# Attention inside a fused transformer layer: scores in four row groups, values in four column strips, a mask carried by the operands of the maxima, and a new order of the first two tiles

## What was changed

Six things change; their core is in the diff.

1. Scores of tiles 0 and 1: four heads' pairs are contracted over 32 rows each, in four row groups that write four banks, in place of products over 128 rows. The maxima are laid out for this (`nmr`), and their one-hot (`hot`) too.
2. Values of all tiles: each matmul of 128 output rows becomes four of 32 output rows (`strips`).
3. Maxima of tiles 2 and 3: half of the rows of the queries' operand hold the mask and half of the rows of `km` hold a one-hot, so the separate mask matmul falls away; each bank takes two matmuls of 256 columns. SyncE places mask and queries into `qm`.
4. The mask is no longer prepared by VectorE; ScalarE subtracts 1 and the factor sits in `both`. The mask's transfer is split in two, and `pack` rides with the keys' transfer.
5. The first tile: VectorE normalizes it, it is split in halves, and `batch_values` comes after the first scores. VectorE copies the values out.
6. The lists of all engines have a new order up to the first hidden bank; TensorE gets six more matmuls without a use of their result (`keep_warm`).

```diff
+            def place_mask():
+                sp.wait_ge(bT_hi, 2)
+                for side in range(SIDES):
+                    for u in range(PARTS, U):
+                        src = bT[0:SK, cols(u)].unsqueeze(1).to_broadcast([SK, KT, T])
+                        copy(qm[mask_rows(side), u - PARTS, side, :, :], src).then_inc(mask_in, DMA)
+            def place_queries(u):
+                qh_done.wait(sp, u)
+                for side in range(SIDES):
+                    copy(qm[side_rows(side), u - PARTS, side, :, :], qh[side_rows(side), :, :]).then_inc(qm_in.sem, DMA)
...
+            def mask_one_hot():
+                act.wait_ge(both_done, 1)
+                act.wait_ge(km_done, KT * NB)
+                for side in range(SIDES):
+                    r, h = mask_rows(side), side_heads(side)
+                    act.activation(km[r, NB - 1, :, h, :], both[r, 0, :].unsqueeze(1).unsqueeze(1).to_broadcast([SK, KT, SH, SK]),
+                                   ACT.Copy).then_inc(km_one, 1)
...
+                    if u >= PARTS:
...
+                        for side in range(SIDES):
+                            last = pe.matmul(out[:, side * T:(side + 1) * T], qm[:, u - PARTS, side, g, t * P:(t + 1) * P],
+                                             km[:, by_batch(u), g, side_heads(side), :].rearrange("p h k -> p (h k)"), start=True, stop=True)
+                        last.then_inc(smax_full.sem, 1)
+                        continue
...
-            def first_scores(u, *pairs):
-                for i in pairs:
-                    if i == 0:
-                        ql_done.wait(pe, u)
...
-                    for j in (2 * i, 2 * i + 1):
-                        g, heads = j // PT, slice(2 * (j % PT), 2 * (j % PT) + 2)
-                        out = fb[i][:, j % 2 * T:(j % 2 + 1) * T]
-                        k_hi, k_lo = (k[:, 0, g, heads, :].rearrange("p h k -> p (h k)") for k in (km, kml))
-                        pe.matmul(out, k_hi, qh[:, g, :], start=False, stop=False)
-                        pe.matmul(out, k_hi, ql[:, g, :], start=False, stop=False)
-                        pe.matmul(out, k_lo, qh[:, g, :], start=False, stop=False)
+            def first_scores(u, *groups):
+                for g in groups:
+                    ql_done.wait(pe, u, g)
...
+                    for keys, rows in ((km, qh), (km, ql), (kml, qh)):
+                        for r in range(PT):
+                            part = slice(r * PR, (r + 1) * PR)
+                            pe.matmul(fb[r][:, g * T:(g + 1) * T], keys[part, 0, g, 2 * r:2 * r + 2, :].rearrange("p h k -> p (h k)"),
+                                      rows[part, g, :], start=False, stop=False)
+            def first_maxima(u):
...
+                for g in range(KT):
+                    for r in range(PT):
+                        part = slice(r * PR, (r + 1) * PR)
+                        last = pe.matmul(fb[r][:, g * T:(g + 1) * T], hot[part, g, :, :].rearrange("p h k -> p (h k)"), mr[part, u, :],
+                                         start=False, stop=g == KT - 1)
...
+            def strips(a, j, t, v):
+                for q in range(PT):
+                    part = slice(q * PR, (q + 1) * PR)
+                    last = pe.matmul(sc[t][part, j * 2 * VW:(j + 1) * 2 * VW], pT[:, a % 2, j, t * P + q * PR:t * P + (q + 1) * PR],
+                                     v, start=True, stop=True)
+                return last
+            def first_values(a, *banks):
...
+                    pT_done.wait(pe, a, i)
+                    for t in range(NT):
+                        for j in (i, i + PT):
+                            last = strips(a, j, t, vv[:, 0, j, :, :].rearrange("p h v -> p (h v)"))
...
             queries(0, 0, 1)
+            keep_warm(my, 1)
+            first_scores_for_max()
             batch_values()
-            scores_for_max(0, 0, 1, 2, 3)
-            first_scores(0, 0, 1)
+            first_bias(0, 0, 1, 2, 3)
+            turn_x(1)
+            first_scores(0, 0)
             turn_max(0)
-            first_scores(0, 2)
-            first_maxima(0, 0, 1)
-            turn_x(1)
-            first_scores(0, 3)
-            first_maxima(0, 2, 3)
+            first_scores(0, 1)
+            first_maxima(0)
             queries(1, 0, 1)
-            first_values(0, 0, 0, 1, 2, 3)
-            scores_for_max(1, 0, 1)
+            first_values(0, 0, 1, 2, 3)
+            scores_for_max(1, 0, 1, 2, 3)
             turn_x(2)
-            scores_for_max(1, 2, 3)
-            first_values(0, 1, 0, 1, 2, 3)
+            keep_warm(my, 5)
+            first_bias(1, 0, 1, 2, 3)
+            turn_max(1)
+            turn_x1(0)
             first_scores(1, 0, 1)
-            turn_max(1)
-            first_scores(1, 2, 3)
-            first_maxima(1, 0, 1, 2, 3)
-            first_values(1, 0, 0, 1)
-            turn_x1(0)
-            queries(2, 0)
-            first_values(1, 0, 2, 3)
-            queries(2, 1)
-            first_values(1, 1, 0, 1)
+            first_maxima(1)
             gate(0, 0)
             gate(0, 1)
-            for i in range(0, FT, 2):
-                hidden_base(0, i)
+            hidden_base(0, 0)
+            hidden_base(0, 2)
+            queries(2, 0, 1)
             turn_lowrank(0)
-            first_values(1, 1, 2, 3)
+            hidden_base(0, 4)
+            first_values(1, 0, 1)
+            hidden_base(0, 6)
+            first_values(1, 2, 3)
             first_hidden(0)
...
+            def normalize_x():
+                rstd1.wait(dve, 0)
+                for t in range(NT):
+                    dve.tensor_scalar(xn[:, t, :], xt[:, 0, t, :], mv1[:, 0, t, 0:1], ri1[:, 0, t:t + 1], ALU.subtract, ALU.mult
+                                      ).then_inc(xn_done.sem, 1)
...
             statistics_x(0)
-            mask_bias(early_cols)
+            dve.memset(nmr[:, :, :, :, :], 0.0).then_inc(nmr_clear, 1)
+            normalize_x()
             queries_weight_low()
-            bias_low(0, early_cols)
-            split_x(0)
+            first_split_x()
             keys_low(0)
             keys_low(1)
+            bias_low(0)
             statistics_x(1)
             split_queries(0)
             maxima(0, 0, 1, 2, 3)
             for h in range(2):
                 dve.memset(vv[h * SK:(h + 1) * SK, :, :, h, HD], 1.0).then_inc(vone_done, 1)
+            values_out()
+            split_x(1)
             statistics_x(2)
-            split_x(1)
             split_queries(1)
-            mask_bias(later_cols)
-            maxima(1, 0, 1)
+            attended(0)
+            maxima(1, 0, 1, 2, 3)
             split_x(2)
-            maxima(1, 2, 3)
-            first_attended(0)
-            first_attended(1)
-            bias_low(1, later_cols)
             split_x1(0)
...
+            routing(0)
+            bias_low(1)
+            output_bias()
             split_queries(2)
-            routing(0)
             attended(1)
-            output_bias()
```

More of the change, by code:

```diff
@@ L56 @@
 PACK = C_GB + E
+SIDES = 2
+SH = HT // SIDES
 class Events:
@@ L109, in build @@
         kbd = sb("kbd", [P, NP, 2, SK], F32R)
-        hot = sb("hot", [P, H, SK], F32R)
+        hot = sb("hot", [P, KT, 2, SK], F32R)
+        own = sb("own", [P, 2 * KT])
         vv = sb("vv", [P, NB, NP, 2, VW])
@@ L187, in build @@
         stat1, aggr1, var1 = Events(sem("stat1"), NT), Events(sem("aggr1"), NT), Events(sem("var1"), 2)
-        rstd1, shift1 = Events(sem("rstd1")), Events(sem("shift1"))
+        rstd1, shift1 = Events(sem("rstd1")), Events(sem("shift1"), first=1)
         xn_done = Events(sem("xn_done"), NT)
-        xT_full, xh_done, xl_done = Events(sem("xT_full")), Events(sem("xh_done")), Events(sem("xl_done"))
+        xT_full, xh_done, xl_done = (Events(sem(n), KT) for n in ("xT_full", "xh_done", "xl_done"))
         q_full, qh_done, ql_done = Events(sem("q_full"), KT), Events(sem("qh_done"), KT), Events(sem("ql_done"), KT)
@@ L198, in build @@
         stat2, aggr2, x1b_done = (Events(sem(n), NT) for n in ("stat2", "aggr2", "x1b_done"))
-        var2, rstd2, shift2 = Events(sem("var2"), 2, first=1), Events(sem("rstd2"), first=1), Events(sem("shift2"), first=1)
-        first_var, first_rstd, first_shift = (sem(n) for n in ("first_var", "first_rstd", "first_shift"))
+        var2, rstd2, shift2 = Events(sem("var2"), 2), Events(sem("rstd2")), Events(sem("shift2"))
         x1n_done = Events(sem("x1n_done"), NT)
@@ L219, in smax_ps, with x_ps, q_ps @@
             return (fb[i] if u == 1 or u == 0 and i >= KT else sc[i % KT])[:, :]
+        def x_ps(n, k):
+            return fb[0][:, 0:T] if n == 0 and k == 1 else mx[:, k * T:(k + 1) * T]
+        def q_ps(n, g):
+            return fb[1][:, 0:T] if n == 0 and g == 1 else mx[:, g * T:(g + 1) * T]
         def by_batch(u):
@@ L225, in cols, with side_rows, mask_rows, side_heads @@
             return slice(u * T, (u + 1) * T) if t is None else slice(u * T + t * P, u * T + (t + 1) * P)
```

(133 more changed lines are left out.)

283 lines of the change are left out of this document (137 added, 146 removed).

## The computation

```python
# per batch: x [512, 256], ctx [64, 256], mask [512, 64]
q = split_heads(layernorm(x) @ Wq.T + bq)          # 16 heads of 16
k = split_heads(ctx @ Wk.T + bk)
v = split_heads(ctx @ Wv.T + bv)
scores = einsum('bhqd,bhkd->bhqk', q / 4, k) + ((1 - mask) * -10000.0)[:, None]
x = x + tanh(g_xattn) * merge_heads(softmax(scores) @ v)

z = layernorm(x)
top1 = argmax(z @ gate_W.T + gate_b)               # one of 8 experts, rank 4
base = z @ wi_W.T + wi_b                           # 256 -> 1024
lora = (z @ lora_A[top1].T) @ lora_B[top1].T
x = x + tanh(g_ffn) * (relu(base + lora) @ wo_W.T + wo_b)
```

## The kernel as it stood

| | |
|---|---|
| Median of 3 runs | 120.94 us (120.62 to 594.92) |
| The profiled execution: its own time | 120.83 us |
| Its span, slowest of 8 cores | 119.1 us (117.3 to 119.1) |
| Busy: TensorE, its weight loads | 111.1 us (93%), 103.8 us (87%) |
| Busy: VectorE, ScalarE, GpSimd | 62.3 us (52%), 53.1 us (45%), 40.7 us (34%) |
| TensorE busy in 22 to 30, 30 to 40, 40 to 48 us | 7.98, 9.21, 7.51 us |
| Mean granted TensorE clock in 8 to 16 us | 0.79 (1.00 in 16 to 100 us) |

### Profiler output for the unedited kernel

The page is one execution under the profiler, slowest core; times in us unless marked ns, Lnnn a source line. Parts: engine busy times, 40 slices in busy tenths (PEclk is TensorE's granted clock), DMA queues, the critical chain, the costliest instruction groups (busy, mean ns, idle before and its releaser), DMA issues.

```text
span 119.1 us, 2199 instructions; the slowest of 8 cores (117.3 to 119.1 us)
## 1 busy us (share of the span) xinstructions
PE 111.1 (93%) x827; PEld 103.8 (87%) x827; DVE 62.3 (52%) x181; ACT 53.1 (45%) x98; POOL 40.7 (34%) x80
## 2 busy tenths in 40 slices
PE   4958999999997999999999999999999998999991
PEld 3737879999987988889899999899999998899990
DVE  3318385249941397986813088766223915823311
ACT  7636285987187503473943222547522252024200
POOL 6524939219779990623500003500000152000000
PEclk9996799999999999999999999999999999999999
DMA  3999978200021144200100024411010000110011
GB/s 92 172 287 362 229 156 240 116 0 3 11 55 40 37 97 102 66 0 6 44 0 0 6 55 100 110 43 44 0 50 0 0 0 24 29 44 0 0 44 44
DMA packets 5964, 8.06 MB, mean 68 GB/s; under 512 B 1055, under 2 KB 4512, under 8 KB 5826
## 3 DMA queue, kind: packets, MB, share of 16 engines
q1 hardware_dynamic: 5954, 7.93, 25.0%
HBM read 4.91 MB, written 1.05 MB: 50 GB/s over the span
## 4 chain that ended last, share of the span: by engine, by line
PE 64%; DVE 15%; ACT 6%; DMA 6%; issue 3%; POOL 2%; SPq 1%; ACTq 0%; POOLq 0%; DVEq 0%
DMA bt<-maskT 6%; PE fb L823 5%; PE fb L796 5%; PE fb L825 5%; PE fb L824 5%; PE fb L797 5%; PE fb L798 5%; PE sc L747 4%; PE sc L736 3%; PE fb L805 3%; PE mx L632 2%; PE sc L657 2%; PE sc L659 2%; DVE sc L1010 2%; PE mx L633 2%
## 5 line engine op out<-in xcount | busy, mean ns | idle before, releaser
L1075 DVE SCALAR_TENSOR_TENSOR hl<-fb,hh 128x512 fp32r<-128x512 f32 x16 | 11.0, 686 | 16.2 <-ACT hh L523 16.2
L823 PE MATMUL fb<-wo,hh 128*128 128x256 f32 x64 | 18.7, 292 | 0.4 <-DVE hl L1075 0.4
L523 ACT ACTIVATE hh<-fb 128x512 fp32r<-128x512 f32 x16 | 9.5, 596 | 20.6 <-PE fb L805 20.6
L796 PE MATMUL fb<-x1h,wi 128*128 128x256 f32 x64 | 18.5, 288 | 0.0
L825 PE MATMUL fb<-wo,hl 128*128 128x256 f32 x64 | 18.0, 281 | 0.0
L824 PE MATMUL fb<-wo,hh 128*128 128x256 f32 x64 | 18.0, 281 | 0.0
L797 PE MATMUL fb<-x1l,wi 128*128 128x256 f32 x64 | 18.0, 281 | 0.0
L798 PE MATMUL fb<-x1h,wi 128*128 128x256 f32 x64 | 17.9, 280 | 0.0
L343 POOL TENSOR_TENSOR ve<-mv,eps 128x2 f32<-128x2 f32 x3 | 0.6, 200 | 36.5 <-DVE mv L1038 36.5
L823 PEld LDWEIGHTS fb<-wo,hh 128*128 128x128 f32 x64 | 12.0, 188 | 0.8 <-DVE hl L1075 0.6
L824 PEld LDWEIGHTS fb<-wo,hh 128*128 128x128 f32 x64 | 12.1, 189 | 0.1
(11 more groups left out here) (146 smaller groups left out, 272.1 us busy)
## 6 DMA issues: line engine op xcount, KB each, us to landing
xt<-x SPq DMA_DIRECT2D x4, 256.0 KB, 8.5
wi_raw<-wiT SPq DMA_DIRECT2D x2, 512.0 KB, 8.7
wo_raw<-woT SPq DMA_DIRECT2D x1, 1024.0 KB, 14.8
qs<-qh SPq DMA_DIRECT2D x16, 64.0 KB, 2.0
y<-x SPq DMA_DIRECT2D x8, 128.0 KB, 1.7
qs<-ql SPq DMA_DIRECT2D x8, 64.0 KB, 2.0
lb_raw<-lowT SPq DMA_DIRECT2D x1, 392.0 KB
kb_raw<-kbundle SPq DMA_DIRECT2D x1, 384.0 KB, 6.9
```

The source lines that it names most:

```text
L523: act.activation(hh[:, 2 * i:2 * i + 2, :], pairs_of(fb[i]), ACT.Relu).then_inc(hh_done.sem, 1)
L796: pe.matmul(out, wi[:, 0, k, c], x1h[:, f % 2, k, :], start=k == 0, stop=False)
L823: pe.matmul(o, hh[:, i, c], wo[:, i, 0, :], start=i == 0, stop=False)
L1075: dve.scalar_tensor_tensor(hl[:, 2 * i:2 * i + 2, :], pairs_of(fb[i]), 0.0, hh[:, 2 * i:2 * i + 2, :].bitcast(F32), ALU.max, ALU.subtract) ...
```

## On the chip

Change in run time: -8.3%.

The changed kernel takes 110.89 us (median of 3 runs, 110.15 to 111.17) where the kernel before took 120.94: a ratio of 0.917, with a 95% interval of 0.906 to 0.928. It is faster by 8%. The prediction was 113, with 109 to 117.5 as its range. Some executions fall into a slower state, with the cores of one die longer at a lower clock; they, and the one of 594.92 us of the kernel before, are left out of all comparisons.

A forecast was written before the change was run, and what follows sets the result against it. The prediction took TensorE to bound the kernel from about 48 us on. From 120.9 us it took 8.0 for the earlier feed-forward part, added 3.6 back, took 1.8 (mask) and 1.5 (strips): 113.2, said as 113; range 109 to 117.5 us.

The forecast's parts named there:

- TensorE as the bound from 48 us on: From about 48 us TensorE bounds the kernel: in 60 to 80 us busy for all 20.00 us, 0.12 us an instruction.
- Tile 0's feed-forward part 8 us earlier: Tile 0's transposes for its feed-forward part, at 37.03 us before, were expected about 8 us earlier.
- start and order: Before tile 0's transposes: values' projection off the path 1.5 us, mask 0.5, VectorE taking tile 0's values first 4.
- 3.6 back for work moved behind: Work now following tile 0's transposes: half of tile 1's values 1.7 us, its scores 1.3, half of tile 2's queries 0.6.
- The strips, 1.5 us: Values in column strips: quarter-column loads but four times as many; only 1.5 us off some 10 over three tiles.
- Row groups, 2 us: Tile 0's scores and maxima, 3.8 us: four row groups running together take half off, 2 us.
- The mask matmuls, 1.8 us: In the full stretch, eight mask matmuls' worth of 0.23 us falls away: 1.8 us off.
- The rivals, 124 and 117 us: 124 us: row groups and strips don't overlap, shape switches drain the array; about 117: only the new order pays. No chances given.

## Review

### Why the prediction was right, and where it missed

**The main cause.** The kernel was bound by TensorE nearly throughout (busy 93% of its span), and the change took work away from it: matmuls that use a part of the array now run beside each other. The values' column strips are the largest part. With the values whole again in the changed kernel it took 116.5 us in place of 110.9; by the mean span of the cores that is 5.4 us of the whole gain of 9.7, and it is by this span that the parts are given here. A tile's values took 3.4 us before and 1.4 us in strips. With the scores of tiles 0 and 1 contracted over all 128 rows again the kernel took 112.6 us (1.8 us), and with the mask of tiles 2 and 3 in its own matmuls 111.7 us (0.7 us, less certain). With all three undone, so that only the new order, the new start and the moved work were left, it took 119.1 us, 1.5 us below the kernel before.

**TensorE as the bound from 48 us on: right.** In 60 to 80 us it is busy for 19.77 of 20 us after the change, 20.00 before.

**Tile 0's feed-forward part 8 us earlier: three quarters of it as a position, less as a gain.** Its transposes moved from 35.4 to 29.3 us (medians of the cores), by 6.1. VectorE, which used to start on tile 0's values 4 us after they were there, now takes them as they end. The prediction counted 6 us of the 8 for start and order, and 3.6 back for work moved behind, 2.4 net. Two terms of the 3.6 were misread: only a quarter of tile 1's values (0.85 us, not 1.7) stood ahead of the transposes, and tile 2's queries (0.6) stood behind them already. The order and the start alone gave 1.5. How much of that is the start stays open: the run with the mask ahead of the first split again moved the first scores by under 1 us, and tile 0's values came no later than in the changed kernel.

**The strips, 1.5 us: the step that failed.** "I count only 1.5 off" over three tiles' values was a term of the sum sized far too small: undoing the strips in the changed kernel cost 5.4 us. Four times as many instructions don't cost four times the slots: 64 recorded ones pass in 0.70 us, 0.011 us each, where whole ones stood 0.107 us apart, and the mean weight load went from 191 to 109 ns. The prediction had the 1.71 us of half a tile's whole matmuls before it, and did not ask how short a slot can get. What sets the slot is not separated: the weight loads stand as close as the matmuls in both forms (16 whole ones in 1.87 us, 64 of strips in 0.65), and both the columns of a load and the number that run beside each other changed at once. The Trainium skill, "TensorE: Matmul & The Clock Gate", section "Step-by-step: what each phase is for", says that the time of a weight load goes by the number of columns; the 109 against 191 ns agree in direction, but not in proportion to 32 against 128 columns. The Trainium skill, "TensorEngine Tiling (Array Packing)", section "Instruction Overhead", says that each matmul on trn2 has an overhead of some 60 cycles. This kernel's strips stand 26 cycles apart (worked out from 0.011 us at the full clock of 2.4 GHz), so such an overhead is no floor for matmuls that use different columns of the array.

**The strips pay more in the changed kernel.** This was not in the prediction. Put alone into the kernel before, the strips gave 3.3 us, in the changed kernel 5.4. In the old order VectorE began on tile 0's values only at 27.8 us, behind maxima of tile 1 (23.6 in the new order), and TensorE waited 2.0 us for tile 1's exponentials. That the order makes the difference is a reading of these waits: the two kernels differ in the row groups and the mask as well, and no run has the strips with the new order alone.

**Row groups, 2 us: right in size, in part by luck.** The prediction took half off the scores of tile 0 and counted tile 1's, at 1.3 us, only as moved. In fact a dozen products went from 1.4 to 0.56 us in both tiles, 1.7 us a tile, and of these 3.4 us only 1.8 came through: with the scores over all rows again, the transposes of tile 0 came 0.6 us later and the stretch behind them took 0.9 us more. Part of what tile 0 saved went into a hole in its values. The Trainium skill, "TensorE: Matmul & The Clock Gate", section "Measured speedup vs the span model", has 3.07 times for four row groups of 512 columns; here, with 256 columns, it is 1.4 / 0.56 = 2.5 times.

**The mask matmuls, 1.8 us: too large.** The run with the mask in its own matmuls gives 0.7 us (1.5 by the ratios to the kernel before, whose intervals touch). The prediction took the matmuls off and put nothing against them, but the transfers that replace them aren't free: SyncE's queue issues them and the stacked operands one after another from 37.0 to 49.5 us, and tile 2's scores waited 0.8 us for the last of the queue.

**The rivals, 124 and 117 us.** In the first, small matmuls have a slot of their own and the array drains at each switch. The traces show the opposite: strips stand 0.011 us apart, 12 row-group products take 0.56 us, and strips between matmuls of full width (0.70 us between hidden matmuls) leave no idle time that the waits list. The matmul behind a half tile's strips takes 0.31 us in the chain, behind whole values 0.20, so the return to the full width costs some 0.1 us (an estimate from these two rows) and not the 5 us in all that this rival needs. In the second only the new order pays; alone, it gave 119.1 us.

**The sum.** Forecast were 2.4 (start and order) + 2 (row groups) + 1.8 (mask) + 1.5 (strips) = 7.7 us. The runs give 1.5 + 1.8 + 0.7 + 5.4 = 9.4 us, and the whole change 9.7. The term of the strips was 3.9 us too small, those of start and order and of the mask 0.9 and 1.1 too large. So the sum came nearer to the measured time than its terms did, since two errors stood against the largest one; the time came out 2.1 us below the forecast.

### What to carry to other kernels

Where TensorE is the bound, read the distance between matmuls from the chain of waits and not from the duration of one: a whole float32 instruction of 34 moving columns took a slot of 0.107 us beside some 0.117 for one of 256 columns, so the slot did not go by the moving columns, and four strips passed in 0.044 us. Size such a change by the slot, and check at each place that the engines behind it (here ScalarE's exponentials and VectorE's division) can take the result earlier; if they can't, change the order with it. When parts of a change are undone one at a time, compare more than two or three times of the whole program: here the spans of all cores over all executions added up (7.9 us one by one, 8.2 together), where differences of ratios with an interval of 1.3 us did not settle a part of 1 us. An earlier start on an engine that is full afterwards is worth only what leaves that engine or what idle time it fills, so add up what is moved behind it.

### What the runs showed of the hardware that was not expected

**A hole inside the strips.** On all 8 cores of the changed kernel, after exactly 109 of the 128 recorded strips of tile 0, TensorE stood still for 1.1 to 2.0 us (1.90 on the profiled core), and then went on. In the timeline of the profiled core:

```profile
20.17 1.14 PE L778 MATMUL sc<-vv,pT 128*32 128x34 f32 x109
23.20 0.38 PE L778 MATMUL sc<-vv,pT 128*32 128x34 f32 x19 [1.90 <-issue]
```

With the mask's own matmuls and with the mask first it is the same 109 on all cores, with 1.3 to 2.4 us and 0.8 to 2.4 us. With whole values there is no such hole. With the scores over all rows, where tile 0's strips start at 21.5 to 22.5 us and not at 20.1 to 20.8, all 128 pass, but on two cores TensorE stood still for 0.6 us before the last recorded strip of tile 1; several cores of the other kernels with the new order have a hole (0.2 to 0.7 us) at that place too. In the old order, with 64 strips at 23.2 and 64 at 26.8 us, there is none. So the place is fixed in the list of instructions, and whether and how long TensorE stands there hangs on when it comes. The instruction queue moved more in every kernel with strips; these are the lines of the kernel after and of the one with whole values:

```profile
q8 instruction: 9, 0.15, 0.6%
```

```profile
q8 instruction: 6, 0.10, 0.4%
```

That TensorE had run ahead of its instructions, which have to arrive while the inputs are still being loaded (193 GB/s in 16 to 22 us of the changed kernel, 69 in 22 to 30), fits the fixed place but was only argued; the holes in tile 1's strips come at 37 to 42 us, where far less is moved (49 GB/s in 30 to 40 us of the changed kernel): no run takes the transfers or the instructions away by themselves.

**The clock.** The granted clock fell to its lower level in some cores of nearly every kernel, and not always in the same place: in the kernel before on the profiled core at 8 to 16 us, after TensorE had been idle for 1.2 us in front of the first transposes; in the changed kernel on core 5 alone, in 22 to 30 us (mean 0.79), behind the hole. There the matmuls of tile 1's maxima stood 0.43 us apart, nearly twice the usual 0.23, as at 1.2 GHz.

```profile
22.00:30.00 8.00, 6.80 (x44) 5.37 (x44) 6.05 (x18) 4.56 (x10) 6.40 (x10) 0.79 0.29 69
```

It is not what the change gained: cores without the fall span 117.3 to 118.1 us before and 107.4 to 109.0 after. Its cost is about a microsecond: the one core with the fall spans 119.1 us before and 109.2 after, where the medians of all cores are 117.7 and 108.4. What brings it about stays open. Core 2 of the changed kernel had the longest hole, 2.0 us, and kept its clock, and with whole values and no hole the clock fell on two cores, in the same stretch.
